# ScalarE normalises all four tiles of a block, the shift moves behind the scans, first_best moves back, and block 0 is loaded in quarters

## The chip, the cores and the metric

The kernel runs on one core of a Trainium2 chip. The time is the device time of one execution in microseconds; lower is better. A core has a matrix engine (TensorE, PE in the profile), a vector engine (VectorE, DVE), an engine for functions of single elements (ScalarE, ACT), a general engine (GpSimd, POOL), and SyncE (SP), which here only issues transfers. Each engine works through its own queue in order and waits at semaphores for the others.

## The reference

```python
def reference(x, ctx_2048, w, u, router_w, gate_w, up_w, down_w):      # x, ctx: (64, 64, 256)
    x = x + wkv(w, u, layernorm(x), ctx_2048)       # k = layernorm(x), v = ctx
    h = layernorm(x)
    logits = h @ router_w.T                         # 8 experts, 2 best, only the best is used
    weight = softmax of the two best logits, first entry
    out = down_e(silu(gate_e(h)) * up_e(h)) * weight      # e: the best expert of each row
    return x + out

def wkv_step(p, q, o, kt, vt):                      # over the 64 positions of a sequence, per channel
    no = max(o, u + kt)
    y = (exp(o - no) * p + exp(u + kt - no) * vt) / (exp(o - no) * q + exp(u + kt - no))
    no2 = max(w + o, kt)
    p, q, o = exp(w + o - no2) * p + exp(kt - no2) * vt, exp(w + o - no2) * q + exp(kt - no2), no2
```

## The kernel before

The 4096 rows are worked on in eight blocks (0 to 7) of 512 rows, each four tiles of 128 rows. A block goes through a software pipeline: in step s every engine works on block s, s−1, s−2, s−3 or s−4, each at another stage. There are twelve steps. `step(t, s)` in each engine's program is the order of its queue, written out by hand; t = (i, h) is block 2i + h, and every buffer exists twice (h = 0, 1).

Of block s: **stats1** on VectorE (L849: mean and variance of each row into mv), **ln1** and rstd on ScalarE, **shift1** on VectorE (L861: **nmr** = −mean × rstd, 128 × 4 numbers), **normalise** on ScalarE (L538: tiles 0, 1 and 2 into xn) and **normalise_last** on GpSimd (L396: tile 3), then on TensorE **to_channels** (L684: eight transposes, so that channels lie on the partitions).

Of block s−1: **exp_k** on ScalarE (L489: ek = exp(k), in two halves of channels), **exp_ku** (eb), the **sk scans** on VectorE (L868: the running sum of ek with decay), **weigh** on GpSimd (L371: ev = ek × v) and the **sv scans** on VectorE.

Of block s−2: **denominator** on GpSimd (L393: eb + sk), **log_den** (L502) and invert (L508) on ScalarE, which make the quotient as exp(−ln), **read_out** on TensorE, **divide** on VectorE (L877: yt), **residual** on GpSimd (L383: x2t = yt + x). Of block s−3: **logits** and **rows** on TensorE (transposes back) and **evacuate** on ScalarE (L469, in two halves; it frees the one pair of banks that rows writes). Of block s−4: **keep_logits** and **stats2** on VectorE (L897, L907), ln2 and rstd2 on ScalarE, and SyncE stores the rows. start_y on ScalarE follows evacuate and stands ahead of the next exp_k.

`setup_bonus`, `setup_decay` and `setup_router` (L816 to L843, VectorE) prepare the decay, the factors of u (**diag**) and the router's weights; exp_wu on ScalarE (L518) stands between them. The constants kc (identity, eps and tables) are loaded on ScalarE's queue ahead of w, u and the router; in the trace these four are issued at 0.73, 1.21, 1.76 and 2.31 us.

After the last block, `first_best` (L925, VectorE; columns are tiles of 128 rows, 32 in all) marks each row's best expert, in a piece of 24 columns in step 9 and a last one of 8. TensorE ranks the marks (rank, L714); **upto** (L981) starts a chain of small operations on VectorE that ends with **lo_b** and hi_b, the place of each row in the order of experts. From them come at_hi, num_hi and at_lo (VectorE, GpSimd and ScalarE share at_lo), and TensorE multiplies these to the table by which GpSimd gathers the rows for the 39 expert tiles. These fill the rest of the time.

Of the kernel before, what the change touches and what calls it, by code (L numbers as in the profile page):

```python
# [17 lines left out]
P = 128  # L18
# [5 lines left out]
JT = NB // P  # L24
# [44 lines left out]
def build(nc, x, x_t, ctx_t, w, u, router, gate_up_t, down_t, consts, out):  # L69
# [3 lines left out]
    with ctx:  # L73
# [140 lines left out]
        x_in, xt_in, v_in, rows_out = (sems(n, 2) for n in ("x_in", "xt_in", "v_in", "rows_out"))  # L214
        six1_ready, mv1_ready, lnv1_ready, rstd1_ready, nmr1_ready, xn_ready = (sems(n, 2) for n in (
# [100 lines left out]
        def _(sp):  # L316
            def load_rows(t):
                i, h = t
                wait(sp, xn_ready[h], 2 * i)
                sp.dma_start(xr[h][:, :, :], x_v[:, 2 * i + h]).then_inc(x_in[h], 16)  # L320
# [35 lines left out]
            load_rows((0, 0))  # L356
# [6 lines left out]
        def _(pool):  # L363
# [32 lines left out]
            def normalise_last(t):  # L396

                i, h = t
                wait(pool, x_in[h], 16 * (i + 1))
                wait(pool, nmr1_ready[h], i + 1)  # L400
                wait(pool, kt_ready[h], 2 * i)
                j = JT - 1
                nc.gpsimd.tensor_scalar(xn[h][:, j, :], xr[h][:, j, :], rstd1[h][:, j:j + 1], nmr1[h][:, j:j + 1],
                                        ALU.mult, ALU.add).then_inc(xn_ready[h], 1)

            def step(t, s):
# [4 lines left out]
                if active(s, 0):  # L411
                    normalise_last(t)
# [44 lines left out]
        def _(act):  # L457
            act.dma_start(kc[:, :], consts).then_inc(const_in, 16)
            act.dma_start(wu[:, 0, :], w).then_inc(wu_in, 16)
            act.dma_start(wu[:, 1, :], u).then_inc(wu_in, 16)  # L460
            act.dma_start(rw[:, :], router).then_inc(rw_in, 16)
# [75 lines left out]
            def normalise(t):  # L537
                i, h = t  # L538
                wait(act, x_in[h], 16 * (i + 1))
# [46 lines left out]

            act.wait_ge(const_in, 16)
# [3 lines left out]
            exp_wu()  # L591
# [221 lines left out]
        def _(dve):  # L813
# [15 lines left out]

            def setup_router():  # L830
# [8 lines left out]
                vec.tensor_copy(order_b[:, :], kc[:, K_ORDER:K_ORDER + P])  # L839
                vec.tensor_copy(iota_b[:, :], kc[:, K_IOTA:K_IOTA + P])  # L840
                vec.tensor_copy(tile_b[:, :], kc[:, K_TILE:K_TILE + NT])
# [265 lines left out]
```

## Time and profile before

| | us |
|---|---|
| time, median of three runs (lowest to highest) | 236.34 (236.08 to 238.09) |
| time of the profiled execution | 236.46 |
| its span, first to last instruction | 234.4 |
| mean granted TensorE clock over the span | 0.882 |
| busy: TensorE, VectorE, GpSimd, ScalarE | 176.5, 171.0, 146.1, 104.1 |

The expert tiles take from about 120 us to the end; what the change touches lies before that. A row of the timeline gives the start in us from the first instruction, the duration in us of a run of like instructions, the engine, the line, the operation, what it writes and reads, how many instructions, and in brackets how long the engine had been idle before it and what ended that. "shared" is one large buffer in which several tiles lie, among them the rows of x, xn, v and ek: an activation that writes shared from a bank is exp_k, one that writes shared with nmr and rstd is normalise.

### The profile page before, as it was taken

To read this page: it belongs to the slowest core of one execution; us is meant where nothing else is said; L and a number is where in the kernel's file an instruction comes from. 1 tells how busy PE (TensorE), PEld (TensorE's weight loads), DVE (VectorE), ACT (ScalarE), POOL (GpSimd) and SP (SyncE) were. 2 spreads that over 40 slices of the span, in tenths; PEclk is the share of its full clock that TensorE was granted. 3 is DMA by queue.
4 is the path that set the end of the run, shared out by engine and by line. 5 is a ranking of instruction groups with operands and counts; after the bars stand their busy time and mean duration, and the time that the engine had idled before them with its cause. 6 is when DMAs were issued, how large, how long until landed. Compare 5 with 4: busy or idle time off the path is not lost.

```text
span 234.4 us, 3706 instructions
## 1 busy us (share of the span) xinstructions
PE 176.5 (75%) x824; PEld 124.3 (53%) x825; DVE 171.0 (73%) x511; ACT 104.1 (44%) x271; POOL 146.1 (62%) x144
## 2 busy tenths in 40 slices
PE   0224888697969789840308999999999999999930
PEld 0212346566665565730205777777777776776720
DVE  0589889999999999779943676766677665865630
ACT  2563877958769676233502333333323333232200
POOL 1085397695959695204446377777777777777550
PEclk9999999977967997755555999999999999999985
DMA  6469185776977356214013133333323233333200
GB/s 199 142 235 325 37 299 173 254 230 238 281 250 253 117 183 184 93 44 145 3 36 103 47 97 109 93 100 94 107 91 112 73 114 91 112 79 99 70 11 0
DMA packets 20679, 31.19 MB, mean 133 GB/s; under 512 B 2510, under 2 KB 14294, under 8 KB 20664
## 3 DMA queue, kind: packets, MB, share of 16 engines
q1 hardware_dynamic: 16472, 21.27, 27.3%
q0 software_dynamic: 3744, 9.51, 13.8%
q10 hardware_dynamic: 448, 0.23, 0.5%
q8 instruction: 6, 0.10, 0.2%
q14 instruction: 9, 0.07, 0.1%
HBM read 22.45 MB, written 9.47 MB: 136 GB/s over the span
## 4 chain that ended last, share of the span: by engine, by line
DVE 33%; PE 23%; issue 16%; POOL 12%; DMA 6%; ACT 5%; POOLq 1%; DVEq 1%; ACTq 0%
PE bank L765 11%; POOL shared L436 7%; DVE sv L874 6%; PE bank L785 6%; DVE six L854 5%; DMA shared<-x_rows,get_id 4%; DVE sk L874 4%; POOL out L442 4%; DVE yt L884 3%; DVE six L913 3%; PE bank L741 2%; DMA shared<-x 2%; DVE at_lo L1006 2%; ACT eb L508 2%; DVE nmr L865 2%
## 5 line engine op out<-in xcount | busy, mean ns | idle before, releaser
L765 PE MATMUL bank<-wgu,ngt 128*128 x156 | 54.3, 471 | 0.1
L442 POOL DMA_INDIRECT out<-ob,put_id x39 | 39.7, 1018 | 18.2 <-issue 11.7
L436 POOL DMA_INDIRECT shared<-x_rows,get_id x39 | 38.1, 977 | 17.9 <-issue 9.8
L785 PE MATMUL bank<-wdn,hht 88*128 x156 | 40.1, 380 | 0.0
L613 ACT ACTIVATE ngt<-bank 128x256 f32<-128x256 f32 x39 | 15.0, 384 | 41.5 <-PE bank L741 41.5
L1032 DVE TENSOR_SCALAR ng<-shared 128x256 f32 (+1 forms) x39 | 19.0, 488 | 19.7 <-DMA shared<-x_rows,get_id 19.1
L765 PEld LDWEIGHTS bank<-wgu,ngt 128*128 128x128 f32 x156 | 27.1, 193 | 9.6 <-issue 1.5
L691 PE MATMUL bank<-kc,shared 128*128 128x128 f32 x64 | 13.1, 371 | 22.2 <-ACT shared L543 22.2
L383 POOL TENSOR_TENSOR x2t<-yt,shared 128x512 f32<-128x512 f32 x15 | 18.8, 1272 | 16.0 <-DVE yt L884 16.0
L785 PEld LDWEIGHTS bank<-wdn,hht 88*128 88x128 f32 x156 | 26.5, 190 | 2.4 <-issue 0.2
L620 ACT ACTIVATE sg<-bank 128x176 f32<-128x176 f32 x39 | 12.4, 317 | 34.3 <-PE bank L765 34.3
L1043 DVE TENSOR_TENSOR hh<-bank,sg 128x176 f32<-128x176 f32 x39 | 13.1, 335 | 16.6 <-ACT sg L620 16.5
L691 PEld LDWEIGHTS bank<-kc,shared 128*128 128x128 f32 x64 | 10.4, 192 | 24.2 <-ACT shared L543 14.6
L371 POOL TENSOR_TENSOR ev<-shared 128x512 f32<-128x512 f32 x16 | 20.1, 1278 | 3.3 <-ACT shared L489 3.3
L679 PE MATMUL bank<-ev,diag 128*128 128x512 f32 x32 | 20.3, 718 | 2.1 <-DVE sv L874 1.1
L741 PE MATMUL bank<-kc,ng 128*128 128x128 f32 x78 | 15.8, 286 | 6.0 <-DVE ng L1032 6.0
L393 POOL TENSOR_TENSOR eb<-eb,sk 128x504 f32<-128x504 f32 x16 | 19.8, 1264 | 0.5 <-DVE sk L874 0.5
L1061 DVE SCALAR_TENSOR_TENSOR ob<-bank,wt,shared 128x256 f32<-128x256 f32 x39 | 18.4, 472 | 1.1 <-PE bank L785 0.9
L654 PEld LDWEIGHTS bank<-rwt,x2t 128*128 128x128 f32 x128 | 16.7, 205 | 3.8 <-issue 3.2
L874 DVE TENSOR_TENSOR_SCAN sk<-bank,shared 128x512 f32<-128x512 f32 x16 | 18.6, 1200 | 0.0
L874 DVE TENSOR_TENSOR_SCAN sv<-bank,ev 128x512 f32<-128x512 f32 x16 | 18.6, 1198 | 0.0
L680 PE MATMUL bank<-sv,kc 128*128 128x504 f32 x32 | 17.9, 644 | 0.0
(102 smaller groups left out, 298.0 us busy)
## 6 DMA issues: line engine op xcount, KB each, us to landing
x_rows<-row SPq DMA_DIRECT2D x8, 532.0 KB, 3.8
shared<-x SPq DMA_DIRECT2D x8, 512.0 KB, 4.0
shared<-ctx_t SPq DMA_DIRECT2D x8, 512.0 KB, 6.0
shared<-x_t SPq DMA_DIRECT2D x8, 512.0 KB, 4.0
wgu<-gate_up_t SPq DMA_DIRECT2D x8, 352.0 KB, 6.0
wdn<-down_t SPq DMA_DIRECT2D x8, 176.0 KB
shared<-x_rows,get_id POOLq DMA_INDIRECT x39, 2.8
out<-ob,put_id POOLq DMA_INDIRECT x39, 2.5
```

The lines of the kernel that those rows point to most:

```text
L371: nc.gpsimd.tensor_tensor(ev[h][:, g, :], ek[h][:, g, :], vt[h][:, g, :], ALU.mult).then_inc(ev_ready[h], 1)
L383: nc.gpsimd.tensor_tensor(x2t[h][:, g, :], yt[h][:, g, :], xt[h][:, g, :], ALU.add).then_inc(x2t_ready[h], 1)
L393: nc.gpsimd.tensor_tensor(now, now, by_seq(sk[h][:, g, :])[:, :, 0:T - 1], ALU.add)\
L436: pool.indirect_dma_start(out=xg[:, n, :], out_offset=None, in_=scratch, in_offset=bass.IndirectOffsetOnAxis(ap=get_id[:, n:n + 1], axis=0 ...
L442: pool.indirect_dma_start(out=out, out_offset=bass.IndirectOffsetOnAxis(ap=put_id[:, n:n + 1], axis=0), in_=ob[n % 4][:, :], in_offset=Non ...
L679: nc.tensor.matmul(num_ps[g][:, :], diag[:, g, :], ev[h][:, g, :], start=True, stop=False)
L691: last = nc.tensor.transpose(kt_ps[g][:, j * P:(j + 1) * P], xn[h][:, j, g * P:(g + 1) * P], ident)
L741: last = nc.tensor.transpose(ngt_ps[k % 2][:, g * P:(g + 1) * P], ng[k][:, g * P:(g + 1) * P], ident)
L765: last = nc.tensor.matmul(gu_ps[k % 2][:, 0:2 * I], ngt[k][:, g, :], wgu_flat[:, g, bass.ds(at, 2 * I)], start=(g == 0), stop=(g == G - 1))
L785: last = nc.tensor.matmul(o_ps[k % 2][:, 0:C], hht[k][:, a, :], wdn_flat[:, a, bass.ds(at, C)], start=(a == 0), stop=(a == 1))
L874: vec.tensor_tensor_scan(state[h][:, g, :], decay_ps[g][:, :], data[h][:, g, :], 0.0, ALU.mult, ALU.add).then_inc(done[h], 1)
L1032: vec.tensor_scalar(ng[k][:, :], xt_[:, 0:C], xt_[:, MEAN:MEAN + 1], xt_[:, RSTD:RSTD + 1], ALU.subtract, ALU.mult).then_inc(ng_ready[k], 1)
```

## The change

ScalarE normalises all four tiles and signals after two and after four of them; GpSimd's normalise_last is gone. From step 3 on, shift1 stands behind the sk scans instead of ahead of them. setup_bonus comes first on VectorE, the casts of the tables move between the first statistics and the first shift, and setup_router moves from behind step 1 to ahead of it. exp_wu comes first on ScalarE, and w and u are loaded ahead of the constants. The rows of block 0 are loaded as four transfers, each with its own semaphore. first_best takes 28 columns at once behind the last add and keep_logits of block 6, and 4 at the end. The second half of block 7's stats2, with its aggregates, moves behind lo_b.

```diff
+            def load_first_rows():
+                for j in range(JT):
+                    sp.dma_start(xr[0][:, j, :], x_v[:, 0, j]).then_inc(x0_in[j], 16)
...
-            load_rows((0, 0))
+            load_first_rows()
...
             def step(t, s):                                   # GpSimd
...
-                if active(s, 0):
-                    normalise_last(t)
...
-            act.dma_start(kc[:, :], consts).then_inc(const_in, 16)
             act.dma_start(wu[:, 0, :], w).then_inc(wu_in, 16)
             act.dma_start(wu[:, 1, :], u).then_inc(wu_in, 16)
+            act.dma_start(kc[:, :], consts).then_inc(const_in, 16)
...
             def normalise(t):
-                for j in range(JT - 1):
-                    last = nc.scalar.activation(xn[h][:, j, :], xr[h][:, j, :], ACT.Identity,
-                                                bias=nmr1[h][:, j:j + 1], scale=rstd1[h][:, j:j + 1])
-                last.then_inc(xn_ready[h], 1)
+                for half in range(2):
+                    for j in (2 * half, 2 * half + 1):
+                        last = nc.scalar.activation(xn[h][:, j, :], xr[h][:, j, :], ACT.Identity,
+                                                    bias=nmr1[h][:, j:j + 1], scale=rstd1[h][:, j:j + 1])
+                    last.then_inc(xn_ready[h], 1)
...
+            exp_wu()
             act.wait_ge(const_in, 16)
             ln1((0, 0))
             get_rstd1((0, 0))
             normalise((0, 0))
-            exp_wu()
...
             def stats1(t):
                 for j in range(JT):
+                    if t == (0, 0):
+                        wait(dve, x0_in[j], 16)
                     last = vec.bn_stats(six1[h][:, j, :], xr[h][:, j, :])
...
             def step(t, s):                                   # VectorE
-                if active(s, 0):
+                if active(s, 0) and s < 3:
                     shift1(t)
-                if s == BLOCKS + 1:
-                    for h in range(2):
-                        dve.wait_ge(logit_read[h], BLOCKS // 2 - 1)
-                    first_best(0, NT - 2 * JT)
                 if active(s, 1):
                     scan(back(t, 1, 2), sk, ek, ek_ready, sk_ready)
+                if active(s, 0) and s >= 3:
+                    shift1(t)
...
+            setup_bonus()
             stats1((0, 0))
+            setup_tables()
             shift1((0, 0))
-            setup_bonus()
             setup_decay()
+            setup_router()
...
-            run_blocks(step, 1, 2)
-            setup_router()
-            run_blocks(step, 2, 3)
+            run_blocks(step, 1, 3)
...
             keep_logits(late)
+            dve.wait_ge(logit_read[0], BLOCKS // 2)
+            dve.wait_ge(logit_read[1], BLOCKS // 2 - 1)
+            first_best(0, NT - JT)
             stats2(late)
             keep_logits(final)
-            dve.wait_ge(logit_read[0], BLOCKS // 2)
             dve.wait_ge(logit_read[1], BLOCKS // 2)
-            first_best(NT - 2 * JT, NT)
-            stats2(final)
+            first_best(NT - JT, NT)
+            stats2_half(final, 0)
             dve.wait_ge(rank_ready, 1)
...
+            stats2_half(final, 1)
+            stats2_join(final)
             per_tile = [P, NT, TILES]
```

On VectorE at the start, from the second decay copy on, the order before is this (sk and sv of block 0, then setup_router with the casts, then the statistics of block 2).

```order
L874 SCALAR_TENSOR_TENSOR sk<-bank,shared 128x512 x2
L874 SCALAR_TENSOR_TENSOR sv<-bank,ev 128x512 x2
L833 TENSOR_REDUCE rsum<-rw 8x1
L835 TENSOR_SCALAR diag<-kc,exp_u 128x128 x2
L838 TENSOR_SCALAR rmean<-rsum 8x1
L839 CAST order_b<-kc 128x128
L840 CAST iota_b<-kc 128x128
L841 CAST tile_b<-kc 128x32
L843 TENSOR_SCALAR rwc<-rw,rmean 8x256
L854 BN_STATS six<-shared 128x6 x4
```

Now setup_router follows the second decay copy and stands ahead of block 1's statistics; behind sv of block 0 the statistics of block 2 come next.

```order
L820 COPY bank<-exp_w 128x8x63
L833 TENSOR_REDUCE rsum<-rw 8x1
L835 TENSOR_SCALAR diag<-kc,exp_u 128x128 x2
L838 TENSOR_SCALAR rmean<-rsum 8x1
L840 TENSOR_SCALAR rwc<-rw,rmean 8x256
L853 BN_STATS six<-shared 128x6 x4
L857 BN_AGGR mv<-six 128x2 x4
L864 SCALAR_TENSOR_TENSOR nmr<-mv,rstd 128x4
L873 SCALAR_TENSOR_TENSOR sk<-bank,shared 128x512 x2
L873 SCALAR_TENSOR_TENSOR sv<-bank,ev 128x512 x2
L853 BN_STATS six<-shared 128x6 x4
```

The diag operations thus moved from behind sv of block 0 to ahead of all work on block 1.

On VectorE in step 4 (the row statistics are block 0's, nmr is block 4's, the scans block 3's, the divide block 2's), before:

```order
L913 BN_STATS six<-row 128x6 x4
L917 BN_AGGR row<-six 128x2 x4
L865 SCALAR_TENSOR_TENSOR nmr<-mv,rstd 128x4
L874 SCALAR_TENSOR_TENSOR sk<-bank,shared 128x512 x2
L884 TENSOR_TENSOR yt<-bank,eb 128x8x63 x2
L874 SCALAR_TENSOR_TENSOR sv<-bank,ev 128x512 x2
```

And now:

```order
L911 BN_STATS six<-row 128x6 x4
L918 BN_AGGR row<-six 128x2 x4
L873 SCALAR_TENSOR_TENSOR sk<-bank,shared 128x512 x2
L864 SCALAR_TENSOR_TENSOR nmr<-mv,rstd 128x4
L883 TENSOR_TENSOR yt<-bank,eb 128x8x63 x2
L873 SCALAR_TENSOR_TENSOR sv<-bank,ev 128x512 x2
```

nmr changed places with the two sk scans.

On VectorE after the last block (first and hot end the last piece of first_best, the row statistics are block 7's), before:

```order
L935 TENSOR_REDUCE first<-cand 128x8
L936 TENSOR_TENSOR hot<-kc,first 128x8x8
L913 BN_STATS six<-row 128x6 x4
L917 BN_AGGR row<-six 128x2 x4
L981 SCALAR_TENSOR_TENSOR upto<-same_e,bank 128x256
L984 TENSOR_SCALAR part_nt<-upto 128x8
```

Now, around the same upto and, nine operations later, around lo_b:

```order
L941 TENSOR_REDUCE first<-cand 128x4
L942 TENSOR_TENSOR hot<-kc,first 128x4x8
L911 BN_STATS six<-row 128x6 x2
L987 SCALAR_TENSOR_TENSOR upto<-same_e,bank 128x256
L990 TENSOR_SCALAR part_nt<-upto 128x8
```

```order
L1001 TENSOR_SCALAR hi_b<-part_hi 128x32
L1002 SCALAR_TENSOR_TENSOR lo_b<-hi_b,slot 128x32
L911 BN_STATS six<-row 128x6 x2
L918 BN_AGGR row<-six 128x2 x4
L1007 TENSOR_TENSOR at_hi<-iota_b,hi_b 128x1248
L1010 TENSOR_TENSOR num_hi<-at_hi,tile_b 128x32x39
```

Two of the four statistics and all aggregates moved from ahead of upto to between lo_b and at_hi.

## Rows read from the trace of the kernel before

**Rows 1.** Timeline of a middle step, from one x2t to the next.
```profile
57.76 2.50 POOL L383 TENSOR_TENSOR x2t<-yt,shared 128x512 f32<-128x512 f32 x2 [2.27 <-DVE yt L884]
...
60.24 1.08 ACT L489 ACTIVATE shared<-bank 128x512 f32<-128x512 f32 x2
...
61.51 0.72 ACT L502 ACTIVATE eb<-eb,shrink 128x504 f32<-128x504 f32 x1 [0.20 <-POOL eb L393]
...
62.66 2.50 POOL L371 TENSOR_TENSOR ev<-shared 128x512 f32<-128x512 f32 x2
...
64.28 0.90 DVE L865 SCALAR_TENSOR_TENSOR nmr<-mv,rstd 128x4 f32<-128x4 f32 x1
...
65.49 1.57 ACT L543 ACTIVATE shared<-shared,nmr,rstd 128x256 f32<-128x256 f32 x3
...
67.11 1.97 PE L691 MATMUL bank<-kc,shared 128*128 128x128 f32 x8 [1.82 <-ACT shared L543]
...
68.17 2.49 POOL L383 TENSOR_TENSOR x2t<-yt,shared 128x512 f32<-128x512 f32 x2 [2.27 <-DVE yt L884]
...
70.64 1.08 ACT L489 ACTIVATE shared<-bank 128x512 f32<-128x512 f32 x2
```

**Rows 2.** The eight nmr by source line: duration in ns, shortest, median and longest.
```profile
L865 DVE SCALAR_TENSOR_TENSOR nmr<-mv,rstd x8: 164/745/914, 8.0 to 74.7; 128x4 f32<-128x4 f32 x8
```

**Rows 3.** Timeline of the transposes of block 7 and the exp_k after them.
```profile
77.53 1.09 PE L691 MATMUL bank<-kc,shared 128*128 128x128 f32 x8 [0.21 <-ACT shared L543]
...
79.77 1.08 ACT L489 ACTIVATE shared<-bank 128x512 f32<-128x512 f32 x2
```

**Rows 4.** Windows over both sets of transposes; the granted clock is third from the end.
```profile
67.10:69.90 2.80, 2.79 (x13) 2.55 (x13) 2.80 (x5) 0.73 (x3) 1.73 (x2) 0.50 0.44 153
77.50:79.10 1.60, 1.53 (x12) 1.29 (x12) 1.60 (x4) 0.75 (x3) 0.52 (x1) 1.00 0.00 0
```

**Rows 5.** Timeline of blocks 0 to 3: statistics, exp_k, ln1, diag, ln1, normalise.
```profile
5.43 1.41 DVE L854 BATCH_NORM_STATS2 six<-shared 128x6 f32<-128x256 f32 x4 [5.43 <-DMA shared<-x]
...
11.95 0.60 ACT L489 ACTIVATE shared<-bank 128x512 f32<-128x512 f32 x1 [0.26 <-PE bank L691]
...
13.39 0.30 ACT L528 ACTIVATE lnv<-mv,kc 128x4 f32<-128x4 f32 x1 [0.84 <-DVE mv L858]
...
19.06 2.00 DVE L835 TENSOR_SCALAR diag<-kc,exp_u 128x128 f32<-128x128 f32 x2
...
23.57 0.30 ACT L528 ACTIVATE lnv<-mv,kc 128x4 f32<-128x4 f32 x1 [3.76 <-DVE mv L858]
...
35.56 1.58 ACT L543 ACTIVATE shared<-shared,nmr,rstd 128x256 f32<-128x256 f32 x3
```

**Rows 6.** Transfers issued on ScalarE's queue: KB, and us from issue to landing.
```profile
kc<-consts ACTq DMA_DIRECT2D x1, 215.5 KB, 3.9
...
wu<-u ACTq DMA_DIRECT2D x1, 1.0 KB, 6.2
```

**Rows 7.** Timeline from step 8 to the table of rows.
```profile
82.33 0.71 ACT L502 ACTIVATE eb<-eb,shrink 128x504 f32<-128x504 f32 x1 [1.48 <-POOL eb L393]
...
91.12 0.32 DVE L931 TENSOR_REDUCE best<-logit 128x24 f32<-128x192 f32 x1
...
93.27 1.47 DVE L884 TENSOR_TENSOR yt<-bank,eb 128x504 f32<-128x504 f32 x2
...
96.69 3.16 PE L654 MATMUL bank<-rwt,x2t 128*128 128x8 f32 x16 [0.33 <-DVE row L904]
...
103.39 0.75 DVE L913 BATCH_NORM_STATS2 six<-row 128x6 f32<-128x256 f32 x2 [0.93 <-ACT row L469]
...
108.58 1.45 DVE L999 TENSOR_TENSOR at_hi<-iota_b,hi_b 128x1248 bf16<-128x1248 bf16 x1
...
108.75 5.04 POOL L426 TENSOR_TENSOR at_lo<-iota_b,lo_b 128x768 bf16<-128x768 bf16 x2 [13.15 <-DVE lo_b L996]
...
110.07 2.61 DVE L1002 TENSOR_TENSOR num_hi<-at_hi,tile_b 128x1248 bf16<-128x1248 bf16 x1
```

More of the change, by code:

```diff
@@ L214, in build @@
         x_in, xt_in, v_in, rows_out = (sems(n, 2) for n in ("x_in", "xt_in", "v_in", "rows_out"))
+        x0_in = sems("x0_in", JT)
         six1_ready, mv1_ready, lnv1_ready, rstd1_ready, nmr1_ready, xn_ready = (sems(n, 2) for n in (
@@ L394, in denominator @@
                         .then_inc(den_ready[h], 1)
[L396 to L404, printed above, removed]
             def step(t, s):
@@ L538, in normalise @@
                 i, h = t
-                wait(act, x_in[h], 16 * (i + 1))
+                wait(act, x_in[h], 16 * (i + h))
                 wait(act, nmr1_ready[h], i + 1)
                 wait(act, kt_ready[h], 2 * i)
-                for j in range(JT - 1):
-                    last = nc.scalar.activation(xn[h][:, j, :], xr[h][:, j, :], ACT.Identity,
-                                                bias=nmr1[h][:, j:j + 1], scale=rstd1[h][:, j:j + 1])
-                last.then_inc(xn_ready[h], 1)
+                for half in range(2):
[3 more added lines that the diff above has]
+                    last.then_inc(xn_ready[h], 1)
             def step(t, s):
@@ L828, in setup_decay, with setup_tables @@
                 last.then_inc(decay_ready, 1)
+            def setup_tables():
+                dve.wait_ge(const_in, 16)
+                vec.tensor_copy(order_b[:, :], kc[:, K_ORDER:K_ORDER + P])
+                vec.tensor_copy(iota_b[:, :], kc[:, K_IOTA:K_IOTA + P])
+                vec.tensor_copy(tile_b[:, :], kc[:, K_TILE:K_TILE + NT])
             def setup_router():
@@ L850, in stats1 @@
                 i, h = t
-                wait(dve, x_in[h], 16 * (i + 1))
+                wait(dve, x_in[h], 16 * (i + h))
                 wait(dve, xn_ready[h], 2 * i)
                 for j in range(JT):
+                    if t == (0, 0):
+                        wait(dve, x0_in[j], 16)
                     last = vec.bn_stats(six1[h][:, j, :], xr[h][:, j, :])
@@ L905, in keep_logits, with stats2_half, stats2_join @@
                 last.then_inc(logit_read[h], 1)
-            def stats2(t):
+            def stats2_half(t, q):
                 i, h = t
-                for j in range(JT):
-                    if j % 2 == 0:
-                        wait(dve, rows_read[h], 2 * i + j // 2 + 1)
+                wait(dve, rows_read[h], 2 * i + q + 1)
+                for j in (2 * q, 2 * q + 1):
                     last = vec.bn_stats(six2[h][:, j, :], row[h][:, j, 0:C])
                 last.then_inc(six2_ready[h], 1)
-                wait_apart(dve, six2_ready[h], i + 1)
+            def stats2_join(t):
+                i, h = t
+                wait_apart(dve, six2_ready[h], 2 * i + 2)
                 for j in range(JT):
@@ L918, in stats2 @@
                 last.then_inc(mv2_ready[h], 1)
+            def stats2(t):
+                stats2_half(t, 0)
+                stats2_half(t, 1)
+                stats2_join(t)
             done = [0]
```

3 lines of the change are left out of this document (removed).

## The prediction

> **What bounds the kernel now.** I read the timeline of one middle step first, because most of the first 95 us repeats it and the chain of waits changes engine there every microsecond. Two loops run through it, and both last 10.4 us. The first goes through GpSimd and VectorE [rows 1]: from the residual x2t at 57.76 to ev at 62.66 (4.90), from there to the end of nmr at 65.18 (2.52), then the two sk scans and a divide up to the next x2t at 68.17 (2.99): 10.41. The reader is to see that nmr, four numbers per partition, takes 0.90 us and ends when ev ends, 62.66 + 2.50 = 65.16. Undisturbed it takes 0.164 [rows 2]. So VectorE stands behind GpSimd there for 0.74 us of each middle step. The second loop goes through ScalarE and TensorE [rows 1]: exp_k at 60.24, six more functions, normalise from 65.49 to 67.06, the transposes at 67.11, and evacuate ahead of the next exp_k at 70.64: 10.40. Its only idle on ScalarE before normalise is 0.20, at log_den. Both loops are full, so a change that shortens one is worth what the other lets through.
>
> The second loop has two lengths. From the first transpose to the next exp_k it is 3.53 us at 67.11 and 2.24 at 77.53 [rows 1, 3]. The granted clock is 0.50 in the first stretch (1.2 GHz) and 1.00 in the second (2.4 GHz) [rows 4]; TensorE had idled 1.82 us before the first and 0.21 before the second. Of the transposes of blocks 3 to 7, those of 4, 5 and 6 are slow, those of 3 and 7 fast.
>
> **The change part by part.** *Start.* Before, the statistics of block 0 begin when its 512 KB have landed at 5.43 and take 1.41 [rows 5]. Quarters let three of four run under the landing; with the last quarter landing no later than the whole did, the end moves from 6.84 to 5.43 + 0.35 = 5.8. Two waits stand ahead now: VectorE's first operation is bonus, which needs w and u, with all statistics queued behind it; and the aggregate needs the constants, which are issued third. The constants landed 3.9 us after their issue at 0.73; u needed 6.2 us and was issued third, 1.03 later, so it landed at 8.0, behind the constants on one queue [rows 6]. First in the queue, I take u at 4 to 5, and the constants, 1.03 later than before, at 5.7 to 6. Bounds: a lead of 1.4 if only the rows count, a loss of 2.9 if u still lands at 8.0. I take 1.0, by the constants' row, the nearest. SP's three more issues, 0.5 apiece like u's and w's, delay the context of block 0 by 1.5; even with u's 6.2 it lands before 10, and ev needs it after 12: nothing.
>
> (The Trainium skill, DMA: Bandwidth & Descriptors, section Anatomy of one DMA, gives a transfer a fixed part of about 2.0 us and 436 GB/s beyond it. By that a quarter takes 2.3 us and the last lands some 0.7 earlier than I take; no quarter is in this trace.)
>
> The three casts lie in VectorE's wait for rstd: nothing, or 0.5 (three of nmr's size [rows 2]) without that cover. ScalarE's fourth tile costs one pitch of normalise, 1.57 / 3 = 0.52 [rows 1], so exp_k of block 0 ends at 12.55 − 1.0 + 0.5 = 12.1, and ln1 of block 1 follows at once, since the decay copies, and behind them the statistics of block 1, no longer wait for exp_wu behind normalise: 12.1 against 13.39, a lead of 1.3 [rows 5]; with nmr of block 1 caught for less, 1.5.
>
> *setup_router* leaves the place between sv of block 0 and the statistics of block 2. Its two diag operations took 2.00 there, beside GpSimd, and ScalarE idled 3.76 before ln1 of block 2 [rows 5]; its six small ones I count at nmr's 0.16 each [rows 2], 2.9 in all. Now it runs while ScalarE normalises block 0 and VectorE has nothing else. Lead at ln1 of block 2: 1.5 + 2.9 = 4.4; bounds 1.5 (if a load or exp_k holds ln1 instead) and 5.3 (the whole 3.76).
>
> *Middle steps.* Blocks 2 and 3 pay the fourth tile, 1.04: a lead of 3.4 at the end of normalise of block 3, which moves from 35.56 + 1.58 = 37.14 to 33.7 [rows 5]. From there the shift behind the scans gives VectorE 0.74 per step: its own work is 10.41 − 0.74 = 9.67. But ScalarE's loop grows: exp_k to normalise 5.25 − 0.20 = 5.05, four tiles 2.09, then 3.58 slow or 2.29 fast (0.05 lies ahead of the transposes): 10.72 or 9.43. What is late next is ScalarE with TensorE. The two scans take 2.99 less one divide (1.47 / 2 [rows 7]), 2.25, so nmr would end at 64.28 + 2.25 + 0.16 = 66.7, and ScalarE wants it at 60.24 + 5.05 = 65.3. This new wait costs nothing once VectorE is 1.4 us further ahead, and a lead on VectorE of 0.7 to 1.0 per step, after the setup taken off it, gives that by block 4. Behind normalise on ScalarE are queued ln2, evacuate and the next exp_k, all 0.52 later: that is the loop just summed. GpSimd loses an operation that ran inside its wait for yt (2.27 idle before x2t [rows 1]): nothing.
>
> From the end of normalise 3 to the exp_k of step 8 there are four rounds of 7.14 and five sets of transposes. With two of five fast, as before: 28.6 + 3 × 3.58 + 2 × 2.29 = 43.9, so exp_k comes at 77.6, and log_den of block 6 follows 1.05 later, at 78.65, where it waited until 82.33 before [rows 7]: lead 3.7. Each fast set more or less is 1.29.
>
> *Tail.* first_best of 24 columns began at 91.12 and the last divide at 93.27 [rows 7]. In its new place, with 28 columns (2.15 × 28 / 24 = 2.5), it stands between the last add and stats2, under TensorE's last logits, 3.16 us [rows 7]; with stats2 it is longer than that, by about what the earlier divide wins: 0, bounds −1 and +1. The last piece has 4 columns instead of 8: up to 0.36, I take 0.3.
>
> The second half of stats2 began at 103.39, after 0.93 of idle, with upto behind it [rows 7]. Taken from there it brings upto forward by its 0.75, by four aggregates (at most 4 × 0.16, I take 0.5) and by the part of the idle that the rank matmuls don't need: 1.25 to 2.2, I take 1.4. It comes back before at_hi: 1.25. There the rows show more: at_hi and num_hi have one size, but num_hi takes 2.61 against 1.45, with GpSimd's two at_lo beside it [rows 7]. I read the 1.16 as the same standing behind GpSimd as at nmr. Now GpSimd gets lo_b 1.25 ahead of at_hi, so its first at_lo runs under statistics, an operation that ev does not hold in the middle steps. Of the 1.25, 0.9 so comes back (bounds 0 and 1.16). Tail: 0.3 + 1.4 − 1.25 + 0.9 = 1.4.
>
> (The Trainium skill, SBUF — State Buffer, section Who interferes with whom, says that VectorE with two SBUF inputs and a GpSimd operation that reads SBUF exclude each other for a whole instruction, and that VectorE with a single input isn't held. nmr at 0.90 and num_hi at 2.61 agree. Without that rule the tail would be 0.5 instead of 1.4.)
>
> **Sum.** Lead 3.7 + 1.4 = 5.1. The profiled execution took 236.46 (span 234.4 and 2.06 around it), 0.12 above the median of 236.34, so it needs no correction: 236.46 − 5.1 = **231.4**. The expert tiles, the second half, are only moved.
>
> **Rivals.** *Cold all through.* The fourth tile leaves TensorE idle 1.82 + 0.31 before the transposes, and all five sets run at 0.50. For it: 1.82 was enough at 67.11 [rows 1, 4]. Against it: two of five were fast. Two slow sets more, 2 × 1.29: 234.0.
>
> *u lands as late as before.* Then bonus ends near 8.3, the statistics near 9.7, 3.9 later than I take, and block 0 carries everything after it: 235.3, no change that can be told. For it: u, 1 KB, landed 3.4 after the 215 KB of constants [rows 6]. Against: it was behind them, now it is ahead.
>
> *VectorE sets the step.* If all sets are fast, ScalarE's 9.43 is below VectorE's 9.67: one fast set, four steps of 9.67 and 1.05: 33.7 + 2.29 + 38.7 + 1.05 = 75.7, which is 2.9 better: 228.5.
>
> *Slower.* The shift behind the scans turns against ScalarE: while nmr comes 1.4 after ScalarE wants it, a slow step is 10.72 + 1.4 = 12.1. It decides if VectorE can't get 1.4 further ahead, say because evacuate or ev holds its stats2 or scans. Four steps: 234.0 + 5.6 = 239.6. Against it: the scans need only ek, there 1.1 after exp_k starts [rows 1].
>
> **How the numbers follow.** Forecast (one to three fast sets) 0.50; cold all through 0.18; late u 0.14; VectorE's step 0.12; slower 0.06. A measurement of this kernel tells about 1% (2.4 us) from no change. Below 234.0 lie the forecast, VectorE's step and about half of the cold case: 0.72. Above 238.7 only the slower one: 0.06. Same: 0.22. The range, 228.4 to 235.3, reaches from VectorE's step to late u and leaves out the slower case and the far ends of the bounds.
>
> **What would show it.** After: nmr of blocks 3 to 7 near 0.16, the sk scans right behind the aggregates; four tiles in 2.1; exp_k to exp_k 10.7 where the transposes are slow and 9.4 to 9.7 where fast; ln1 of block 2 near 19; log_den of block 6 near 78.6; num_hi near 1.45, or at_hi longer by what is left of GpSimd's first at_lo. I am wrong at the start if the first statistic begins at 8, and in the middle if ScalarE idles before normalise until nmr.

## The result, and the profile after

The changed kernel takes 228.98 us (median of four executions, 228.42 to 230.0), the kernel before 236.59 beside it (236.08 to 238.09): a ratio of 0.967, 95% interval 0.962 to 0.973. Repeated with more executions it is 229.18 (228.58 to 229.49), 0.966 (0.963 to 0.969). The forecast was 231.4 us, with a range of 228.4 to 235.3. All times and ratios here leave out the executions that took over 1.5% longer than the fastest of the same kernel.

The profiled executions are 236.46 and 230.0, 6.46 apart. The lead is how much earlier an event comes in the trace after than in the one before; where it grows can be read off events that both traces have:

| event | before | after | lead |
|---|---|---|---|
| nmr of block 0 | 7.99 | 7.14 | 0.85 |
| ln1 of block 1 | 13.39 | 12.03 | 1.36 |
| ln1 of block 2 | 23.57 | 19.04 | 4.53 |
| normalise of block 3 ends | 37.14 | 34.01 | 3.13 |
| log_den of block 6 | 82.33 | 79.00 | 3.33 |
| last piece of first_best ends | 102.02 | 97.55 | 4.47 |
| upto | 104.55 | 98.25 | 6.30 |
| last at_lo on VectorE ends | 116.74 | 110.70 | 6.04 |

First the page: busy time by engine, and the granted clock in 40 slices. ScalarE's busy time rose from 104.1 us by 2.6, GpSimd's fell from 146.1 by 5.3.

```profile
PE 174.6 (77%) x824; PEld 124.0 (54%) x825; DVE 164.8 (72%) x511; ACT 106.7 (47%) x279; POOL 140.8 (62%) x136
...
PEclk9999999797979599755558999999999999999985
```

The timeline of a middle step after, which answers to [rows 1].

```profile
57.11 1.08 ACT L482 ACTIVATE shared<-bank 128x512 f32<-128x512 f32 x2
...
60.50 0.14 DVE L864 SCALAR_TENSOR_TENSOR nmr<-mv,rstd 128x4 f32<-128x4 f32 x1
...
61.40 2.50 POOL L388 TENSOR_TENSOR x2t<-yt,shared 128x512 f32<-128x512 f32 x2 [1.03 <-DVE yt L883]
...
61.91 2.08 ACT L537 ACTIVATE shared<-shared,nmr,rstd 128x256 f32<-128x256 f32 x4
...
64.05 1.97 PE L685 MATMUL bank<-kc,shared 128*128 128x128 f32 x8 [1.91 <-ACT shared L537]
...
67.58 1.08 ACT L482 ACTIVATE shared<-bank 128x512 f32<-128x512 f32 x2
```

nmr now ends at 60.64, 1.27 before ScalarE starts the normalise that needs it. ScalarE has no idle time from exp_k to the end of normalise; its only wait in the round, 2.20 ahead of evacuate's second half, is for TensorE. exp_k to exp_k is 10.47, which is called a round below. The eight nmr by source line (shortest, median, longest, answering to [rows 2]):

```profile
L864 DVE SCALAR_TENSOR_TENSOR nmr<-mv,rstd x8: 134/138/165, 7.1 to 71.0; 128x4 f32<-128x4 f32 x8
```

A set is the eight transposes of one block. Windows over two sets, of block 4 and of block 3 (granted clock third from the end, as in [rows 4]). Of blocks 3 to 7 only block 3's ran at 1.00 (2.4 GHz), the other four at 0.50 (1.2 GHz).

```profile
43.10:45.20 2.10, 2.02 (x10) 2.03 (x11) 2.10 (x5) 0.79 (x4) 2.10 (x3) 0.50 0.16 57
34.00:35.20 1.20, 1.14 (x10) 1.14 (x11) 1.20 (x4) 0.49 (x2) 1.20 (x2) 1.00 0.07 9
```

The start, which answers to [rows 5]:

```profile
3.66 0.17 DVE L812 TENSOR_SCALAR bonus<-wu 128x2 f32<-128x2 f32 x1 [3.66 <-DMA wu<-u]
...
5.57 0.43 DVE L853 BATCH_NORM_STATS2 six<-shared 128x6 f32<-128x256 f32 x1 [0.28 <-DMA shared<-x]
6.11 0.38 DVE L857 BATCH_NORM_AGGREGATE mv<-six 128x2 f32<-128x6 f32 x4
...
8.75 0.46 DVE L835 TENSOR_SCALAR diag<-kc,exp_u 128x128 f32<-128x128 f32 x2
...
12.03 0.29 ACT L521 ACTIVATE lnv<-mv,kc 128x4 f32<-128x4 f32 x1
...
19.04 0.30 ACT L521 ACTIVATE lnv<-mv,kc 128x4 f32<-128x4 f32 x1
...
31.95 2.06 ACT L537 ACTIVATE shared<-shared,nmr,rstd 128x256 f32<-128x256 f32 x4
```

And its transfers, KB each and us from issue to landing, against [rows 6]: u takes 2.4 instead of 6.2, the constants 3.5.

```profile
shared<-x SPq DMA_DIRECT2D x4, 128.0 KB, 2.7
...
kc<-consts ACTq DMA_DIRECT2D x1, 215.5 KB, 3.5
...
wu<-u ACTq DMA_DIRECT2D x1, 1.0 KB, 2.4
```

The tail, against [rows 7]. The last add takes 0.69, since GpSimd's last x2t is over at 90.36. at_hi is 0.35 longer than before, num_hi 0.21 shorter, VectorE's three at_lo together 1.06 shorter.

```profile
79.00 0.72 ACT L495 ACTIVATE eb<-eb,shrink 128x504 f32<-128x504 f32 x1
...
90.38 0.69 DVE L894 TENSOR_TENSOR x2t<-yt,shared 128x512 f32<-128x512 f32 x1
...
91.67 0.39 DVE L937 TENSOR_REDUCE best<-logit 128x28 f32<-128x224 f32 x1
...
92.77 2.18 PE L648 MATMUL bank<-rwt,x2t 128*128 128x8 f32 x16
...
98.25 0.69 DVE L987 TENSOR_TENSOR_SCAN upto<-same_e,bank 128x256 f32<-128x256 f32 x1
...
102.48 3.90 POOL L419 TENSOR_TENSOR at_lo<-iota_b,lo_b 128x768 bf16<-128x768 bf16 x2 [12.13 <-DVE lo_b L1002]
103.47 1.80 DVE L1007 TENSOR_TENSOR at_hi<-iota_b,hi_b 128x1248 bf16<-128x1248 bf16 x1
105.30 2.40 DVE L1010 TENSOR_TENSOR num_hi<-at_hi,tile_b 128x1248 bf16<-128x1248 bf16 x1
...
107.62 3.08 DVE L1014 TENSOR_TENSOR at_lo<-iota_b,lo_b 128x896 bf16<-128x896 bf16 x3
```

### The profile page after: what moved, and what is told of

It is laid out like the page before. It is cut to its first block, busy times and chain, and to the rows that moved or that the text cites. A ratio compares the mean times of both kernels' runs of the same rounds, so it can differ in the third digit from the quotient of the medians.

```text
span 228.1 us, 3699 instructions
## 1 busy us (share of the span) xinstructions
PE 174.6 (77%) x824; PEld 124.0 (54%) x825; DVE 164.8 (72%) x511; ACT 106.7 (47%) x279; POOL 140.8 (62%) x136
## 3 DMA queue, kind: packets, MB, share of 16 engines
HBM read 22.45 MB, written 9.47 MB: 140 GB/s over the span
## 4 chain that ended last, share of the span: by engine, by line
PE 38%; ACT 14%; DVE 14%; issue 13%; POOL 10%; DMA 6%; POOLq 1%; SPq 1%; DVEq 0%; ACTq 0%
PE bank L759 11%; POOL shared L429 7%; PE bank L779 6%; PE bank L685 5%; ACT shared L537 5%; DMA shared<-x_rows,get_id 4%; PE bank L663 3%; POOL out L435 3%; PE bank L673 3%; PE bank L674 3%; PE bank L648 2%; PE bank L735 2%; DVE sv L873 2%; ACT eb L487 2%; ACT eb L501 2%
## 5 line engine op out<-in xcount | busy, mean ns | idle before, releaser
L1040 DVE TENSOR_SCALAR ng<-shared 128x256 f32 (+1 forms) x39 | 18.3, 470 | 20.1 <-DMA shared<-x_rows,get_id 19.5
L685 PE MATMUL bank<-kc,shared 128*128 128x128 f32 x64 | 14.0, 390 | 23.4 <-ACT shared L537 23.4
L685 PEld LDWEIGHTS bank<-kc,shared 128*128 128x128 f32 x64 | 11.1, 203 | 25.4 <-ACT shared L537 16.2
L673 PE MATMUL bank<-ev,diag 128*128 128x512 f32 x32 | 19.4, 693 | 1.4 <-DVE rwt L844 1.4
L462 ACT ACTIVATE row<-bank 128x512 f32<-128x512 f32 x16 | 9.6, 597 | 18.5 <-PE bank L663 18.5
```

The source lines that it names most:

```text
L673: nc.tensor.matmul(num_ps[g][:, :], diag[:, g, :], ev[h][:, g, :], start=True, stop=False)
L685: last = nc.tensor.transpose(kt_ps[g][:, j * P:(j + 1) * P], xn[h][:, j, g * P:(g + 1) * P], ident)
```

## Experiments

The theory under test: a middle step is as long as the longer of two loops, ScalarE with TensorE's transposes (whose length hangs on TensorE's clock) and GpSimd with VectorE; the start is won by what lands first and by setup_router's place; the tail by taking work from ahead of upto and the last divide. The main rivals to it: that GpSimd and VectorE still bound the step, that the clock has no part in it, and that the moves at both ends were covered. All kernels are edits of the changed one, each was timed in six executions beside the kernel before, and every ratio is to the kernel before.

### The changed kernel again

> The changed kernel again. Theory: what its executions differ in (228.4 to 230.0 us so far) is how many of the five sets of transposes of blocks 3 to 7 run at the fast clock, 1.29 us each; expected 228 to 230 us, with one or two fast sets in the profile, and a span that is shorter by about a microsecond for each set more. Rival: the same one fast set in an execution of another length; then the difference lies elsewhere.

229.18 us, ratio 0.966. In this profile the clock changed inside the sets of blocks 4 to 7, so that they lie between the two lengths, 1.71, 1.61, 1.48 and 1.23 us (two of them in the timeline below, with the windows over the same two):

```profile
63.20 1.48 PE L685 MATMUL bank<-kc,shared 128*128 128x128 f32 x8 [1.31 <-ACT shared L537]
73.18 1.23 PE L685 MATMUL bank<-kc,shared 128*128 128x128 f32 x8 [1.18 <-ACT shared L537]
```
```profile
63.10:64.70 1.60, 1.50 (x10) 1.50 (x11) 1.60 (x5) 0.82 (x4) 1.60 (x3) 0.71 0.07 26
73.10:74.50 1.40, 1.32 (x10) 1.32 (x11) 1.40 (x8) 0.80 (x4) 1.40 (x3) 0.82 0.02 7
```

exp_k of step 8 comes at 75.97, 2.07 ahead of the first profile (0.70 of it is there at normalise of block 3, where ln1 did not wait for statistics), and the first gather of rows at 111.39 against 113.53. Yet the execution is only 0.56 shorter (229.44). Most of the rest goes at the start of the experts, where the lead falls from 2.14 to 0.92 by the fourth tile's matmuls (124.88 against 125.80): the four matmuls of the second tile took 2.36 here at a granted clock of 0.57, and 1.35 at 1.00 in the first profile. So the theory holds for the steps, and a second place where the clock decides was missing from it. Here the second tile's line of this profile, then of the first.

```profile
119.75 2.36 PE L759 MATMUL bank<-wgu,ngt 128*128 x4
```
```profile
121.68 1.35 PE L759 MATMUL bank<-wgu,ngt 128*128 x4
```

### Tile 3 back on GpSimd

```diff
-                for half in range(2):                       # ScalarE
-                    for j in (2 * half, 2 * half + 1):
+                for j in range(JT - 1):
...
                 if active(s, 1):                            # GpSimd
                     weigh(back(t, 1, 2))
+                if active(s, 0):
+                    normalise_last(t)
                 if active(s, 2):
                     residual(back(t, 2, 2))
```

> The changed kernel with tile 3 of each block back on GpSimd, between weigh and residual; all else as changed. Theory (the loop of ScalarE and TensorE sets the middle step): each round loses one pitch of normalise, 0.52 us, so a slow round is 9.95 instead of 10.46; with seven blocks 2.5 to 3.5 us faster than the changed kernel, about 226 us, exp_k to exp_k at 9.9 to 10.0, and VectorE (9.67 of own work) next. Rival (the loop of GpSimd and VectorE still holds the step): the round stays at 10.4 and the time at 228.5 to 230, since GpSimd's operation moves x2t back by 0.56.

227.34 us (226.58 to 227.74), ratio 0.958 (0.955 to 0.961), against 0.966 on the same chip: 1.8 us faster than the changed kernel, in the direction of the theory, but less than its 2.5. The timeline shows why. nmr comes every 9.64 (this distance is its pitch), and ScalarE waits 0.57 for it before normalise: in this profile, whose sets last 1.09 to 1.97, VectorE's own work sets the step before ScalarE's shorter round can. exp_k comes every 8.68 to 10.62, not every 9.9 to 10.0.

```profile
49.93 0.13 DVE L874 SCALAR_TENSOR_TENSOR nmr<-mv,rstd 128x4 f32<-128x4 f32 x1
...
59.57 0.14 DVE L874 SCALAR_TENSOR_TENSOR nmr<-mv,rstd 128x4 f32<-128x4 f32 x1
...
59.79 1.58 ACT L547 ACTIVATE shared<-shared,nmr,rstd 128x256 f32<-128x256 f32 x3 [0.57 <-issue]
```

### The shift ahead of the sk scans again

```diff
-                if active(s, 0) and s < 3:
+                if active(s, 0):
                     shift1(t)
...
-                if active(s, 0) and s >= 3:
-                    shift1(t)
```

> The changed kernel with the shift ahead of the sk scans in every step, as before the change. Theory: the two loops of before were equally long, and with four tiles on ScalarE its loop (10.46) is as long as the one of GpSimd and VectorE with the shift in it (10.41), so the shift behind the scans wins nothing while the transposes are slow: within 1 us of the changed kernel, 228.5 to 230.5 us, with nmr at 0.7 to 0.9 us again. Rival (the shift gives 0.74 per step): 5 steps, 3.7 us slower, about 232.7 us.

230.41 us (230.03 to 231.02), ratio 0.972 (0.969 to 0.976): 1.2 us slower, a third of the rival's 3.7 and just past the theory's 1. nmr is back at 0.89 and a pitch of 10.40. ScalarE's exp_k of step 8 hardly moves (76.14 against 75.97 in the profile above); it is VectorE that comes 1.9 later to the last divide (87.58 against 85.68). With no slack behind it, that reaches the table: first gather 112.69 against 111.39.

### TensorE kept busy ahead of the transposes

```diff
+                if keep:                      # 10 from step 3 on
+                    wait(pe, eb_ready[ph], 2 * pi + 1)
+                    for _ in range(keep):
+                        nc.tensor.transpose(kt_ps[0][:, 0:P], ident, ident)
                 wait(pe, xn_ready[h], 2 * i + 2)
```

> The changed kernel with ten more transposes of the identity on TensorE ahead of each of blocks 3 to 7's transposes, in the wait for xn (they write a bank that the real ones overwrite, so the result does not change). Theory: the length of a round is set by the clock that TensorE has when the transposes begin; with TensorE busy in that wait all five sets run at 1.00 and last 1.1 us, a round of ScalarE is 9.17 by itself, VectorE's 9.67 sets the step, and the time falls by four rounds of 0.8, to about 226 us. Rival: the clock does not follow such small work, the sets stay at 1.97 us and the time within 1 us of the changed kernel's.

226.86 us (225.26 to 227.83), ratio 0.956 (0.952 to 0.960): 2.3 us faster than the changed kernel on the same chip. All five sets last 1.09 at a clock of 1.00. exp_k comes every 9.31 to 9.70, nmr every 9.64, and ScalarE waits for it, all by the theory. The ten transposes, the set behind them, and a normalise that waits for nmr:

```profile
49.66 1.25 PE L684 MATMUL bank<-kc 128*128 128x128 f32 x10
52.35 1.09 PE L689 MATMUL bank<-kc,shared 128*128 128x128 f32 x8 [1.44 <-ACT shared L537]
```
```profile
52.30:53.50 1.20, 1.15 (x11) 1.15 (x11) 1.20 (x3) 0.77 (x3) 1.20 (x2) 1.00 0.35 85
```
```profile
59.86 2.08 ACT L537 ACTIVATE shared<-shared,nmr,rstd 128x256 f32<-128x256 f32 x4 [0.35 <-issue]
```

### Both, and the shift beside fast transposes

Tile 3 on GpSimd together with the ten transposes:

> Tile 3 back on GpSimd and the ten more transposes of the identity together, on the changed kernel. Theory (each of the two alone already brought the step down to VectorE's own 9.64): the two don't add in the middle steps, and only the start and the last blocks give something, 0 to 0.6 us below the better of the two, 226.3 to 226.9 us, with nmr at a pitch of 9.64. Rival: they add up, 1.8 and 2.3 us: 225.0 us.

227.09 us (226.05 to 228.06), ratio 0.956 (0.953 to 0.960), nmr at a pitch of 9.64 and ScalarE waiting 0.53 to 0.90 for it. The two don't add: each alone leads to the same bound, VectorE's 9.64, and together they get no lower than the ten transposes alone. Then the ten transposes with the shift ahead:

> The kernel with ten more transposes of the identity and with the shift ahead of the sk scans in every step. Theory: with all sets of transposes fast ScalarE's own round is 9.17, so the loop of GpSimd and VectorE with the shift in it (10.40) sets the step: the fast clock gives nothing, the time is that of the kernel with the shift ahead alone (230.0 to 230.8 us), 3.5 us slower than the ten transposes with the shift behind, and ScalarE waits for nmr. Rival: the shift's place costs what it did beside slow sets, 1.2 us, so about 228 us.

230.64 us (229.58 to 232.47), ratio 0.971 (0.967 to 0.975): what the ten transposes gave is gone, as the theory says. All sets are fast, nmr takes 0.89 to 0.91 and comes every 10.40. One thing that was expected did not come: ScalarE doesn't wait for nmr. It waits up to 1.06 at log_den, for the denominator eb that GpSimd writes:

```profile
58.49 0.72 ACT L495 ACTIVATE eb<-eb,shrink 128x504 f32<-128x504 f32 x1 [0.99 <-POOL eb L398]
```

So the shift's place is worth 3.5 us where all transposes have a clock of 1.00, and 1.2 where most of them have less.

### Less work on VectorE

```diff
-                    last = vec.bn_stats(six2[h][:, j, :], row[h][:, j, 0:C])
+                    last = vec.bn_stats(six2[h][:, j, :], row[h][:, j, 0:C // 4])
```

> The kernel with ten more transposes of the identity, and with the second layer norm's statistics taken over 64 of each row's 256 columns (three quarters of that computation are left out). Theory (VectorE's own 9.64 sets the step there): four statistics shrink by about 0.8 us together, VectorE falls below ScalarE's round of 9.17, and exp_k comes every 9.1 to 9.3 us: four steps of 0.4, 1.6 to 2.2 us faster than the ten transposes alone, and up to 0.8 more in the tail. Rival (something else, such as GpSimd's loop through yt and ev, has 9.64 as well): the pitch stays at 9.6, and only the tail's 0.8 or less is won.

225.4 us (224.89 to 225.97), ratio 0.950 (0.947 to 0.954): 1.4 us below the ten transposes alone. The round is now ScalarE's own, 9.17, with no wait for nmr:

```profile
54.41 1.08 ACT L482 ACTIVATE shared<-bank 128x512 f32<-128x512 f32 x2
...
63.58 1.08 ACT L482 ACTIVATE shared<-bank 128x512 f32<-128x512 f32 x2
```

From the start of normalise 3 to the exp_k of step 8 it takes 40.93 instead of 42.58, 1.65 less, as expected of the steps. The tail gives 0.38 more of the 0.8 expected (exp_k of step 8 to upto, 19.03 instead of 19.41), since upto there waits 0.76 for the rank. With this run the order of bounds is shown. Where the sets have a clock of 1.00, VectorE's 9.64 comes first and ScalarE's 9.17 next; where they have 0.50, ScalarE's 10.47 sets the step.

### setup_router back behind step 1

```diff
+            dve.wait_ge(decay_ready, 1)
+            run_blocks(step, 1, 2)
             setup_router()
-            dve.wait_ge(decay_ready, 1)
-            run_blocks(step, 1, 3)
+            run_blocks(step, 2, 3)
```

> The changed kernel with setup_router back between step 1 and step 2, behind sv of block 0. Theory: the statistics of block 2 stand behind it again, so ln1 of block 2 comes 2.9 to 3.5 us later (near 22 instead of 19), its diag operations take about 2.0 instead of 0.46 because GpSimd's ev or eb runs beside them, and nothing behind gives that back: 2.5 to 3.3 us slower than the changed kernel, about 232 us. Rival: the middle steps are set by ScalarE and have room for VectorE, so most of it is made up by block 7: at most 1.2 us slower.

232.24 us (231.24 to 234.58), ratio 0.979 (0.974 to 0.984), 0.013 above the changed kernel's, some 3 us. ln1 of block 2 comes at 22.85 instead of 19.04, 0.73 of which was there at nmr of block 0; the other 3.08 are setup_router's, and log_den of block 6 (82.86) still carries all 3.86. diag takes 1.54 beside GpSimd's ev (about 2.0 was expected; 0.46 in its new place):

```profile
18.18 1.54 DVE L835 TENSOR_SCALAR diag<-kc,exp_u 128x128 f32<-128x128 f32 x2
18.34 2.54 POOL L376 TENSOR_TENSOR ev<-shared 128x512 f32<-128x512 f32 x2 [1.11 <-ACT shared L482]
```

### The whole stats2 ahead of upto

```diff
-            stats2_half(final, 0)
+            stats2(final)                 # and nothing between lo_b and at_hi
```

> The changed kernel with all of block 7's stats2 ahead of upto again (nothing between lo_b and at_hi). Theory: upto comes later by the half and its aggregates, 1.1 us, less up to 0.6 where it now waits for the rank matmuls; from lo_b to the end of at_lo it is about 8.1 us as before the change instead of 8.3, because what is saved there (1.14) is lost again beside GpSimd's first at_lo (at_hi 1.45, num_hi 2.6, first at_lo on VectorE about 1.1 more elsewhere): 0.4 to 1.0 us slower. Rival (no such hold): the operations keep their 1.80, 2.40 and 3.08, the chain from lo_b shrinks by 1.14, and the time stays within 0.2.

230.27 us (229.63 to 232.33), ratio 0.973 (0.968 to 0.977): 1.2 to 1.6 slower by the ratios, where 0.4 to 1.0 was expected; the profile accounts for 0.96 of it, 1.17 less 0.21. There upto comes 1.87 after the end of first_best instead of 0.70, 1.17 later; from lo_b to the end of at_lo it takes 8.27 instead of 8.48, although 1.15 us of statistics are gone from there. So 0.94 is lost again, where the theory has it:

```profile
96.89 0.66 DVE L987 TENSOR_TENSOR_SCAN upto<-same_e,bank 128x256 f32<-128x256 f32 x1
...
100.93 1.45 DVE L1005 TENSOR_TENSOR at_hi<-iota_b,hi_b 128x1248 bf16<-128x1248 bf16 x1
102.42 2.61 DVE L1008 TENSOR_TENSOR num_hi<-at_hi,tile_b 128x1248 bf16<-128x1248 bf16 x1
104.95 4.14 DVE L1012 TENSOR_TENSOR at_lo<-iota_b,lo_b 128x896 bf16<-128x896 bf16 x3
```
```profile
101.10 5.04 POOL L419 TENSOR_TENSOR at_lo<-iota_b,lo_b 128x768 bf16<-128x768 bf16 x2 [13.87 <-DVE lo_b L1002]
```

GpSimd's two at_lo took 3.90 where the first ran beside statistics, 5.04 here: both sides lose. (The Trainium skill, SBUF — State Buffer, section Who interferes with whom, says that a VectorE instruction with two SBUF inputs and a GpSimd one that reads SBUF shut each other out for a whole instruction, and that one with at most one SBUF input, outside VectorE's two-port modes, isn't held. The rows agree: 1.45 + 2.61 + 4.14 against 1.80 + 2.40 + 3.08, the difference being the 0.92.) The prediction's short form of it left the condition on the modes out, and by the rows a single array is no safety by itself: diag, which reads one array and a column of factors, took 1.54 beside ev with setup_router back and 0.46 in its new place. Which mode it ran in no run shows.

### first_best in its old places

```diff
+                if s == BLOCKS + 1:           # ahead of the sk scans, as before the change
...
+                    first_best(0, NT - 2 * JT)
...
-            first_best(0, NT - JT)
...
-            first_best(NT - JT, NT)
+            first_best(NT - 2 * JT, NT)
```

> The changed kernel with first_best in its old pieces and places: 24 columns in step 9, 8 columns at the end. Theory: the 24 columns (2.1 us) stand ahead of the last divide and hold it by 1 to 2 us, the last add then runs beside GpSimd's last residual again (1.27 instead of 0.69), and the logits of block 7 start later by as much; the last piece takes 0.15 more: 1.0 to 2.5 us slower. Rival (the move is hidden, as the forecast took it at 0): 0.3 us or less.

229.75 us (229.08 to 231.97), ratio 0.969 (0.965 to 0.972): 0.3 to 0.7 slower by the ratios, which alone tell little. Its profile has the same four slow sets as the first one after, so the two can be laid side by side. log_den of block 6 is 0.19 earlier (78.81), the end of first_best 0.69 later (98.24): 0.88. That is below the 1.0 of the theory and well above the rival's 0.3. The last divide waits behind the 24 columns, and the add runs beside GpSimd's x2t (90.82 to 92.08) again:

```profile
89.76 1.47 DVE L883 TENSOR_TENSOR yt<-bank,eb 128x504 f32<-128x504 f32 x2
91.37 1.26 DVE L894 TENSOR_TENSOR x2t<-yt,shared 128x512 f32<-128x512 f32 x1
```

How much the move is worth also hangs on the clock of block 7's logits. With first_best in its old places VectorE waits for them, 1.63 before the change, where they took 3.16 at a granted clock of 0.57, and 1.37 here, where they took 2.90 at 0.62; in the new places it doesn't, with 2.18 at 0.81 in the first profile after.

```profile
99.96 0.19 DVE L902 COPY logit<-bank 128x32 f32<-128x32 f32 x1 [1.63 <-PE bank L654]
```
```profile
96.18 0.19 DVE L901 COPY logit<-bank 128x32 f32<-128x32 f32 x1 [1.37 <-PE bank L648]
```

In the run with the whole stats2 they took 1.87 at 0.95. An estimate from these rows: with 1.87 here they would end 1.03 earlier, more than the 0.88 that the move brings. Whether the move wins anything at that clock is not shown.

### The start: constants first, and block 0 in one transfer

```diff
+            act.dma_start(kc[:, :], consts).then_inc(const_in, 16)
             act.dma_start(wu[:, 0, :], w).then_inc(wu_in, 16)
             act.dma_start(wu[:, 1, :], u).then_inc(wu_in, 16)
-            act.dma_start(kc[:, :], consts).then_inc(const_in, 16)
```

> The changed kernel with the constants loaded ahead of w and u again. Theory (u, 1 KB, lands late only because it stands behind the 215 KB of the constants): u lands near 8 us as before the change, bonus and behind it all statistics of block 0 wait for it, and since VectorE then has no lead everything moves back: the first statistic near 8 instead of 3.9, 3 to 4 us slower than the changed kernel. Rival (u's time is its own, or the aggregates' wait for the constants sets the start): within 1 us.

The theory's mechanism is there, at half its size: u lands at 6.07 (4.4 after its issue), not at 8, and nmr of block 0 comes at 8.90, 1.76 later than in the first profile after. The time is 230.16 us (227.64 to 230.55), but the ratio 0.967 (0.962 to 0.972) can't be told from the changed kernel's, where 3 to 4 us more were expected. Its profile has two fast sets instead of one, which hides 1.28 of the 1.55 that are left at normalise of block 3 (33.50 to 78.31 takes 44.81; in the first profile 31.95 to 78.04, 46.09). What the late u costs in time stays open between 0 and 1.5.

```diff
-                for j in range(JT):
-                    sp.dma_start(xr[0][:, j, :], x_v[:, 0, j]).then_inc(x0_in[j], 16)
+                sp.dma_start(xr[0][:, :, :], x_v[:, 0]).then_inc(x0_in[0], 16)
...
```

> The changed kernel with the rows of block 0 in one transfer of 512 KB. Theory: the statistics wait until about 5.4 and end at 6.8 instead of 6.0; the aggregates follow at once, so the start and with it the whole moves back by 0.8 us, less what SP wins by three issues less: 0.5 to 1.0 us slower. Rival (the constants, which the aggregates need at about 5.2 to 6, set the start): within 0.3 us at the first aggregate.

Theory and rival both missed it: 230.7 us (230.21 to 231.38), ratio 0.973 (0.969 to 0.977), 1.3 to 1.7 slower, and nmr of block 0 at 9.47, 2.33 later. The rows were not what VectorE waited for. With one issue in place of four, the next two 512 KB transfers are issued 1.4 earlier (1.23 and 1.78 instead of 2.61 and 3.08), and u and the constants land in 4.9 and 6.6 us instead of 2.4 and 3.5. The edit thus changes two things at once, the size of the first transfer and the issue of the next two; no run separates them. On VectorE:

```profile
6.18 0.17 DVE L811 TENSOR_SCALAR bonus<-wu 128x2 f32<-128x2 f32 x1 [6.18 <-DMA wu<-u]
...
8.43 0.38 DVE L856 BATCH_NORM_AGGREGATE mv<-six 128x2 f32<-128x6 f32 x4 [0.56 <-DMA kc<-consts]
```

(The Trainium skill, DMA: Bandwidth & Descriptors, section Issuing engines are not separate DMA queues, says that transfers issued by different engines run on the same 16 DMA engines and interleave. The rows fit: the order on ScalarE's own queue is the changed kernel's, and only SP's issues moved.)

## Why the prediction was right

It was right in its mechanisms; one cost taken at nothing was a gain, one term was mis-sized, and the time came 2.4 below the forecast. That left it 0.6 above the low end of the range, which the prediction had taken from a rival, VectorE's step, that did not occur here: that the range held was in part luck. By its own steps:

*Start.* Lead at the aggregates 1.0 forecast, 0.85 measured at nmr; at ln1 of block 1 1.3 and 1.36. u landed at 3.6, earlier than the 4 to 5 taken, the constants at 5.2. One sentence was wrong: that SP's three more issues cost nothing because they only delay the context. In the one-transfer run, without these issues, u and the constants land 2.5 and 3.2 us later and nmr of block 0 comes 2.3 later; whether the delay of the next two transfers or the splitting of the first does this stays open. A quarter took 2.7 against the 2.3 worked out beside the sum (the section of the Trainium skill named there, DMA: Bandwidth & Descriptors, Anatomy of one DMA, gives its figures for transfers issued by GpSimd; SyncE issued these). The end of the statistics, 6.0, was taken at 5.8.

*setup_router.* 2.9 forecast, 3.08 by undoing it; lead at ln1 of block 2 4.4 and 4.53.

*Middle steps.* VectorE's step of 9.67 was shown as 9.64 in three kernels. The end of normalise of block 3 was forecast at 33.7 and came at 34.01 (33.32 in the second profile). From there to exp_k of step 8: 43.9 forecast, 44.03 measured, but by luck: two errors cancel. One fast set instead of two costs 1.28. The slow round was 10.47 instead of 10.72: exp_k to normalise took 4.80, since the wait for eb in [rows 1] had cost 0.45, not the 0.20 of its bracket (log_den began 1.27 after exp_k then, 0.95 now, and ln1 0.72 behind it then, 0.61 now). The new wait of ScalarE for nmr did not appear while sets were slow, as argued, and did appear at 0.35 to 0.9 where they were fast or a tile shorter.

*Tail.* This is the mis-sized term: 1.4 forecast, 2.71 measured (3.33 at log_den of block 6, 6.04 at the end of at_lo). first_best's move was taken at 0 with bounds of ±1, beside 0.3 for the last piece; undoing both costs 0.88, and the lead there grew by 1.14. The step that failed is the reading that its 2.5 under the logits eats what the earlier divide wins: it left out that the last add is then free of GpSimd, 0.69 instead of 1.27. In the rows, the earlier divide brings 1.17 and the add 0.57, so that the lead is 5.07 at the end of the add; from there to keep_logits of block 7 it takes 4.79 instead of 3.82, which costs 0.97, and the shorter last piece wins 0.37. What the divide won and the 28 columns cost thus nearly cancel, as the prediction had it; the add's 0.57 was missing. The part of this gain that hangs on the clock of the logits is open, as said above. Taking the half from ahead of upto brought 1.83, within its bounds of 1.25 to 2.2: 1.17 by the undo, the rest idle time that ran against another wait. The price before at_hi was 1.25 − 0.9 = 0.35 forecast and 0.26 measured, the hold of 0.9 by the undo run 0.94. The size was right, the place mostly not: num_hi was to fall to 1.45 or at_hi to grow, but num_hi still took 2.40, at_hi 1.80, and VectorE's three at_lo brought 1.06.

*What is left.* Lead and tail come to 6.0 in the profiled pair, not 5.1, and the other executions of the changed kernel are 0.5 to 1.6 us faster than the profiled one. In the second profile that is the clock in the sets, less what the clock takes back at the first expert tiles. That the clock explains every other execution is not shown, since those have no profile.

*The rivals.* Cold all through is what the first profile nearly was (four of five sets), and it cost less than its 234.0 because the slow round was shorter and the tail brought more. Late u came about only with the order or the quarters undone. VectorE's step was realised by keeping TensorE busy: 226.9, below the 228.5 given for it by about what the tail brought more. The slower case did not occur.

## What to carry to other kernels

Where two loops are equally long, shortening one shows little until the other is shortened too: the shift's place was worth 1.2 us alone and 3.5 beside transposes at the full clock, so such edits are to be tried in pairs. Before work is moved to an engine in order to free another, see which of them sets the step: of the parts undone here, the fourth tile on ScalarE was the only one without which the kernel was faster (by 1.8 us). At a start, look at what every queue has in flight: here u, 1 KB, took 4.9 us instead of 2.4 when the big transfers of another queue were issued 1.4 us earlier and the first of them whole.

## What the hardware showed

- Ten 128x128 transposes (1.25 us) in TensorE's wait for xn kept the granted clock at 1.00 through all five sets, with up to 1.44 us of idle time still between them and the work. Idle time alone doesn't tell the level: 2.00 us of it stood ahead of a set at 0.50 in the first profile, 2.29 ahead of a set of 1.19 us in the run with the whole stats2. The clock also changes inside a set (0.71 and 0.82 above).
- A transfer of 1 KB took 2.4, 4.4, 4.9 or 6.2 us in four kernels that differ in the order and number of the transfers around it.
- The sixteen matmuls of block 7's logits took 3.16 us at a granted clock of 0.57, 2.90 at 0.62, 2.18 at 0.81 and 1.87 at 0.95.
- A VectorE operation of 128 x 4 numbers (nmr) took 0.14 us behind the scans where GpSimd's ev had ended, 0.74 there where it hadn't (block 3 in the second profile), and 0.89 ahead of them; diag took 0.46 alone and 1.54 to 2.00 beside GpSimd.
